# Spreading the softmax sums over the heads' rows by a 0/1 product on TensorE in four output projections

## The chip, the cores and the metric

One core of a Trainium2 chip runs the whole program in one launch. The metric is the device time of a launch in microseconds (us), as the median of several launches.

## The reference, cut to what matters

The program is eight residual stages over x of 4 batches x 1024 rows x 256 columns. Four of them hold a softmax attention with 16 heads of 16 columns, each followed by an output projection: the fifth stage (attn_a), the sixth and the eighth (the attention inside an MLP stage, ffn), and the seventh (attn_b). What the projection has to compute is, with the softmax written as exponentials and their sums:

```python
a = softmax(scores, axis=-1)                  # = e / sum(e)
out = einsum('bhij,bhjd->bhid', a, v)         # = einsum(e, v) / sum(e)
out = out.transpose(0, 2, 1, 3).reshape(b, s, 256)
x = x + out @ w_out + b_out                   # attn_a, attn_b
x = x + out @ o_w.T                           # ffn, no bias; an rmsnorm of the new x follows
```

The attention before it leaves two tensors in DRAM: `o_transposed` (4 batches x 256 rows, one row for each head and column, 1024 positions) with the sums not yet divided out, and `o_sums` (64 heads of all batches x 1024 positions).

## The kernel before, in words

Each stage is a block in which every engine runs its own program, with semaphores between them and a barrier at the end, so stages do not overlap. The change lies in one function, `project_out` (L2114), called four times: first for attn_a and third for attn_b with a bias, and second and fourth for the MLP stages, where VectorE (DVE) also sums the squares of every row for the norm that follows.

In the order of its queues:

- SyncE (SP) issues every DMA. It loads the sums of each of the 4 batches as 128 partitions x 128 (L2141), then the weight, the bias, and batch 0 of `o_transposed` as 128 partitions x 2 chunks x 1024 (L2147, 1 MB). When DVE has inverted the sums, it writes the inverses back to `o_sums` in DRAM (L2152). Then, for each batch, it waits for that write and reads the inverses again, each row repeated for the 16 rows of its head (L2159, two loads of 512 KB a batch), with the next batch of `o_transposed` ahead of them.
- DVE inverts the sums (L2176), adds the bias to two batches of x (L2172), and multiplies batch 0 with its inverses (`normalise`, two instructions of 128x1024 at L2167). In each round of the loop over the batches it normalises the next batch first, adds the bias to a later one, and then adds the product of this batch to x, a pair of 128-row tiles at a time (L2191), with two sums of squares (L2196) behind each in the MLP stages.
- TensorE (PE) waits for a normalised batch and multiplies it with the weight (L2222): 4 pairs of tiles, each pair 4 products of 128x256 (two tiles x two chunks of 128 rows) into one PSUM bank of 8. A float32 product of the program is two instructions in the profile: 16 products of a batch are the `x32` of a row.
- ScalarE (ACT) only takes the square root of the mean squares at the end of an MLP stage (L2209).

What sets the order around the change is these four programs as written out; there is no planner. The head stage ahead of it waits for its own stores, and the stage behind it starts when DVE has finished.

Of the kernel before, what the change touches and what calls it, by code (L numbers as in the profile page):

```python
# [8 lines left out]
ALU = mybir.AluOpType  # L9
ACT = mybir.ActivationFunctionType  # L10
AX = mybir.AxisListType

P = 128
B, S, D = 4, 1024, 256
NT = B * S // P
TB = S // P
DC = D // P
NEG = -1.0e30
GONE = -3.0e38
NH, HD = 16, 16  # L20
HC = P // HD
# [2092 lines left out]
def project_out(core, name, wout_dram, o_dram, *, target, out_bias=None, rinv=None):  # L2114

    nc = core.nc
    out_dram, sum_dram = o_dram
    with Stage(core, name) as st:
        wout = st.sb("wout", [P, DC, D])
        ot = st.sb("ot", [P, B, DC, S])  # L2120
        inverse = st.sb("inverse", [P, B, DC, S])
        sums = st.sb("sums", [P, B, P])
        if out_bias is not None:
            bias = st.sb("bias", [P, D])
        if rinv is not None:
            squares, root, eps, junk = st.sb("squares", [P, NT]), st.sb("root", [P, NT]), st.sb("eps", [P, 1]), st.sb("junk", [P, 2, D])
            squares_full, root_full = st.sem("squares_full"), st.sem("root_full")
        y = st.ps("y", [P, 8, 512])
        w_in, bias_in = st.sem("w_in"), st.sem("bias_in")
        sums_in, sums_inverted = [st.sem(f"sums_in{b}") for b in range(B)], st.sem("sums_inverted")  # L2130
        inverse_out, ot_in = [[st.sem(f"{n}{b}") for b in range(B)] for n in ("inverse_out", "ot_in")]
        ot_full, y_full, y_used = st.sem("ot_full"), st.sem("y_full"), st.sem("y_used")
        block = st.block()

        def heads_of(b):
            return sum_dram[b * NH:(b + 1) * NH, :]

        @block.sync
        def _(sp):
            for b in range(B):  # L2140
                sp.dma_start(sums[:, b, :], heads_of(b).rearrange("h (a t) -> (h a) t", t=P)).then_inc(sums_in[b], 16)  # L2141
            sp.dma_start(wout[:], wout_dram.rearrange("(c p) n -> p c n", p=P)).then_inc(w_in, 16)
            if out_bias is not None:
                sp.dma_start(bias[:], out_bias.partition_broadcast(P)).then_inc(bias_in, 16)

            def load_heads(b):
                sp.dma_start(ot[:, b], out_dram[b * D:(b + 1) * D, :].rearrange("(c p) t -> p c t", p=P)).then_inc(ot_in[b], 16)  # L2147

            load_heads(0)
            for b in range(B):  # L2150
                sp.wait_ge(sums_inverted, b + 1)
                sp.dma_start(heads_of(b).rearrange("h (a t) -> (h a) t", t=P), sums[:, b, :]).then_inc(inverse_out[b], 16)  # L2152
            for b in range(B):
                if b > 0:
                    load_heads(b)
                sp.wait_ge(inverse_out[b], 16)
                for c in range(DC):
                    rows = sum_dram[b * NH + c * HC:b * NH + (c + 1) * HC, :]
                    sp.dma_start(inverse[:, b, c, :],  # L2159
                                 rows.rearrange("h (o t) -> h o t", o=1).to_broadcast([HC, HD, S])).then_inc(ot_in[b], 16)  # L2160

        @block.vector
        def _(dve):
            def normalise(b):
                dve.wait_ge(ot_in[b], 16 * (1 + DC))
                for c in range(DC):
                    nc.vector.tensor_tensor(ot[:, b, c, :], ot[:, b, c, :], inverse[:, b, c, :], ALU.mult)  # L2167
                dve.drain().then_inc(ot_full, 1)

            def add_bias(b):  # L2170
                tv = target[:, b * TB:(b + 1) * TB, :]
                nc.vector.tensor_tensor(tv, tv, bias[:].rearrange("p (a d) -> p a d", a=1).to_broadcast([P, TB, D]), ALU.add)  # L2172

            for b in range(B):
                dve.wait_ge(sums_in[b], 16)
                nc.vector.reciprocal(sums[:, b, :], sums[:, b, :]).then_inc(sums_inverted, 1)  # L2176
            if out_bias is not None:
                dve.wait_ge(bias_in, 16)
                add_bias(0)
                add_bias(1)  # L2180
                dve.drain()
            normalise(0)
            for b in range(B):
                if b + 1 < B:
                    normalise(b + 1)
                if out_bias is not None and b + 2 < B:
                    add_bias(b + 2)
                for i in range(b * TB // 2, (b + 1) * TB // 2):
                    dve.wait_ge(y_full, i + 1)
                    tv = target[:, 2 * i:2 * i + 2, :]  # L2190
                    nc.vector.tensor_tensor(tv, y[:, i % 8, :].rearrange("p (t d) -> p t d", t=2), tv,  # L2191
                                            ALU.add).then_inc(y_used, 1)
                    if rinv is not None:
                        dve.drain()
                        for t in (2 * i, 2 * i + 1):
                            nc.vector.tensor_tensor_reduce(  # L2196
                                out=junk[:, t % 2, :], in0=target[:, t, :], in1=target[:, t, :], scale=1.0, scalar=0.0,
                                op0=ALU.mult, op1=ALU.add, accum_out=squares[:, t:t + 1])
            if rinv is not None:
                nc.vector.memset(eps[:], RMS_EPS)  # L2200
                dve.drain().then_inc(squares_full, 1)
                dve.wait_ge(root_full, 1)
                nc.vector.reciprocal(rinv[:], root[:])

        if rinv is not None:
            @block.scalar
            def _(act):
                act.wait_ge(squares_full, 1)
                nc.scalar.activation(root[:], squares[:], ACT.Sqrt, bias=eps[:], scale=1.0 / D).then_inc(root_full, 1)  # L2209

        @block.tensor
        def _(pe):
            pe.wait_ge(w_in, 16)
            for b in range(B):
                pe.wait_ge(ot_full, b + 1)
                for k in range(TB // 2):
                    i = b * TB // 2 + k
                    if i >= 8:
                        pe.wait_ge(y_used, i - 7)
                    for t in range(2):  # L2220
                        for c in range(DC):
                            last = nc.tensor.matmul(y[:, i % 8, t * D:(t + 1) * D],  # L2222
                                                    ot[:, b, c, (2 * k + t) * P:(2 * k + t + 1) * P], wout[:, c, :],
                                                    start=(c == 0), stop=(c == DC - 1))
                    last.then_inc(y_full, 1)

LO, HI = TOPK - 8, TOPK  # L2230
# [755 lines left out]
def build(nc, a, out, upto=99):  # L2986
    ctx = ExitStack()
    with ctx:
# [10 lines left out]
        def l1_ffn(name):  # L2999
            with Stage(core, name + "_rows") as st:  # L3000
                xn = st.sb("xn", [P, NT, D])
                rinv = st.sb("rinv", [P, NT])
                project_qkv(core, name + "_qkv", a["f_qkv"], qk_dram, v_dram, col_scale=a["n1"], normed=xn)
                softmax_heads(core, name + "_heads", qk_dram, v_dram, o_dram, causal=True)
                project_out(core, name + "_out", a["f_o"], o_dram, target=xn, rinv=rinv)
                mlp_gated_by_top2(core, name + "_mlp", xn, rinv, a["n2"], a["gate"], a["up"], a["down"])
# [7 lines left out]
            lambda: (project_qkv(core, "attn_a_qkv", a["a_qkv"], qk_dram, v_dram, bias=(a["a_bqk"], a["a_bv"])),  # L3014
                     softmax_heads(core, "attn_a_heads", qk_dram, v_dram, o_dram, causal=False),
                     project_out(core, "attn_a_out", a["a_out"], o_dram, target=core.x, out_bias=a["a_bout"])),
            lambda: l1_ffn("ffn3"),
            lambda: (project_qkv_conv(core, "attn_b_qkv", a["b_qkv"], qk_dram, v_dram,
                                      dict(taps=[a["tq"], a["tk"], a["tv"]], cos=a["cos"], sin=a["sin"],
                                           swap=a["swap"], gamma=a["gamma"], phase=a["phase"], theta=a["theta"])),  # L3020
                     topk_heads(core, "attn_b_heads", qk_dram, v_dram, o_dram,
                                dict(quantiles=a["quantiles"], ranks=a["ranks"])),
                     project_out(core, "attn_b_out", a["b_proj"], o_dram, target=core.x, out_bias=a["b_bias"])),
            lambda: l1_ffn("ffn4"),
        ]
# [90 lines left out]
```

## Time and profile before

| | us |
|---|---|
| time of the kernel, median of 3 runs | 6739.76 (6735.08 to 6742.66) |
| the profiled execution's own time | 6740.86 |
| its span in the profile | 6739.0 |
| TensorE busy | 5222.0 (77%) |
| VectorE busy | 4416.9 (66%) |
| ScalarE busy | 3619.5 (54%) |
| GpSimd busy | 1693.0 (25%) |
| mean granted TensorE clock, share of full speed | 0.864 |

The busy times are sums over stages that differ; they overlap across engines and do not say what a stage waits for. The windows of the projections and their timelines, further down, do.

### The profile page before, as it was taken

The page shows a single profiled execution, that of the slowest core. Times are in us where ns is not written, and L with a number is a line of the kernel's source. Part 1 is how long each engine was busy: PE and PEld are TensorE (multiplying, and loading weights), DVE is VectorE, ACT ScalarE, POOL GpSimd, SP SyncE. Part 2 cuts the span into 40 slices and gives each one's busy share as a digit, 9 for nine tenths or more (in the row PEclk, how much of TensorE's full clock was granted, in tenths as well). Part 3 has the DMA queues.
Part 4 walks back from the last instruction along what each step waited for, and adds up shares of the span by engine and source line. Part 5 has one row for each costly group of instructions (what it writes and reads, how often), then busy time and mean ns, then how long its engine had stood idle before and what let it go on. Part 6 is the DMA issues. An engine that isn't in the chain of part 4 may idle for free. (4 is left out here: it accounts for less than half of the span.)

```text
span 6739.0 us, 117323 instructions
## 1 busy us (share of the span) xinstructions
PE 5222.0 (77%) x33448; PEld 2979.2 (44%) x33513; DVE 4416.9 (66%) x10077; ACT 3619.5 (54%) x6958; POOL 1693.0 (25%) x5172
## 2 busy tenths in 40 slices
PE   7996678977997789979565666666666665799979
PEld 4684565843443534437332333333333333344456
DVE  5434794356775777742686888888888875777631
ACT  2132222213665246632236999999999992266622
POOL 0303003030000000000005766666667761000000
PEclk9898897988999889989786778778877777799989
DMA  2231002335443454420022111111111112544220
GB/s 91 94 111 47 0 0 79 115 101 127 76 71 70 147 88 74 73 72 1 22 83 61 33 35 33 35 34 33 35 33 34 35 26 69 161 67 77 51 68 26
DMA packets 322260, 419.06 MB, mean 62 GB/s; under 512 B 61665, under 2 KB 208994, under 8 KB 321570
## 3 DMA queue, kind: packets, MB, share of 16 engines
q1 hardware_dynamic: 309282, 377.45, 23.7%
q0 software_dynamic: 12288, 33.57, 1.6%
q8 instruction: 291, 4.77, 0.3%
q14 instruction: 399, 3.27, 0.2%
HBM read 257.57 MB, written 152.04 MB: 61 GB/s over the span
## 5 line engine op out<-in xcount | busy, mean ns | idle before, releaser
L2510 ACT ACTIVATE attn_b_heads_signs<-attn_b_heads_scores,attn_b_heads_at_now 128x256 bf16<-128x256 f32 (+6 forms) x1792 | 1464.6, 819 | 67.9 <-POOLq L2651 29.5
L2022 ACT ACTIVATE ffn_heads_pt<-ffn_heads_sct 128x1024 f32<-128x1024 f32 (+3 forms) x768 | 588.4, 810 | 355.4 <-PE ffn_heads_sct L1953 272.1
L2402 PE MATMUL attn_b_heads_sc<-attn_b_heads_ka,attn_b_heads_qa 96*128 96x512 bf16 (+3 forms) x768 | 319.2, 499 | 484.2 <-DVE attn_b_heads_scores L2689 375.0
L2075 DVE TENSOR_REDUCE ffn_heads_nmax<-ffn_heads_sc 128x1 f32<-128x512 f32 (+1 forms) x896 | 586.1, 688 | 150.5 <-PE ffn_heads_sc L1927 83.4
L1924 PE MATMUL ffn_heads_sc<-ffn_heads_ks,ffn_heads_qs 96*128 96x512 bf16 (+3 forms) x1536 | 484.7, 345 | 78.2 <-DMA ffn_heads_v<-v_rows 63.9
L2744 DVE MAX8 attn_b_heads_below<-attn_b_heads_sc 128x8 f32<-128x256 f32 (+6 forms) x448 | 371.0, 833 | 117.1 <-issue 82.8
L2689 DVE TENSOR_SCALAR_CACHE_REDUCE attn_b_heads_scores<-attn_b_heads_sc 128x128 f32<-128x128 f32 (+7 forms) x512 | 373.4, 757 | 91.6 <-PE attn_b_heads_sc L2405 76.0
L1949 PE MATMUL ffn_heads_sct<-ffn_heads_qs,ffn_heads_ks 99*128 99x512 bf16 (+3 forms) x1536 | 410.0, 329 | 8.9 <-ACT ffn_heads_pt L2022 8.1
L2721 DVE TENSOR_SCALAR_CACHE_REDUCE attn_b_heads_above<-attn_b_heads_scores,attn_b_heads_below 128x256 bf16<-128x256 f32 (+6 forms) x448 | 363.1, 872 | 44.2 <-POOL attn_b_heads_below L2628 42.5
L2022 ACT ACTIVATE attn_a_heads_pt<-attn_a_heads_sct 128x1024 f32<-128x1024 f32 (+3 forms) x384 | 297.5, 812 | 176.1 <-PE attn_a_heads_sct L1953 136.2
L2528 ACT ACTIVATE attn_b_heads_pt<-attn_b_heads_sct 128x512 f32<-128x512 f32 x576 | 333.6, 592 | 83.1 <-PE attn_b_heads_sct L2456 81.8
L2075 DVE TENSOR_REDUCE attn_a_heads_nmax<-attn_a_heads_sc 128x1 f32<-128x512 f32 (+1 forms) x448 | 296.4, 689 | 76.7 <-PE attn_a_heads_sc L1927 67.9
L2402 PEld LDWEIGHTS attn_b_heads_sc<-attn_b_heads_ka,attn_b_heads_qa 96*128 96x128 bf16 x768 | 59.3, 107 | 636.8 <-DVE attn_b_heads_scores L2689 496.8
L2510 ACT ACTIVATION_READ_ACCUMULATOR attn_b_heads_signs<-attn_b_heads_scores,attn_b_heads_at_now 128x1 f32 x1792 | 340.4, 190 | 0.0
L2467 PE MATMUL attn_b_heads_ov<-attn_b_heads_pt,attn_b_heads_v 128*32 128x128 f32 x4608 | 289.5, 288 | 60.8 <-ACT attn_b_heads_pt L2528 60.4
L2402 PE MATMUL attn_b_heads_sc<-attn_b_heads_kb,attn_b_heads_qb 96*128 96x512 bf16 (+3 forms) x704 | 243.0, 345 | 110.3 <-DVE attn_b_heads_below L2744 88.3
L1964 PE MATMUL ffn_heads_ov<-ffn_heads_pt,ffn_heads_v 128*32 128x512 f32 (+3 forms) x3072 | 327.0, 499 | 0.0
L1924 PEld LDWEIGHTS ffn_heads_sc<-ffn_heads_ks,ffn_heads_qs 96*128 96x128 bf16 x1536 | 149.8, 99 | 391.6 <-issue 184.1
L2618 POOL TENSOR_TENSOR attn_b_heads_part_of<-attn_b_heads_gap,attn_b_heads_minus_one 128x7 f32<-128x7 f32 x192 | 301.7, 1571 | 29.4 <-issue 3.3
L2449 PE MATMUL attn_b_heads_sct<-attn_b_heads_qb,attn_b_heads_kb 99*128 99x512 bf16 (+3 forms) x768 | 262.5, 385 | 37.5 <-ACT attn_b_heads_qb L2521 21.3
L2782 DVE TENSOR_SCALAR attn_b_heads_cut<-attn_b_heads_scores,attn_b_heads_kth 128x128 bf16<-128x128 f32 (+7 forms) x512 | 226.8, 514 | 93.5 <-issue 93.5
L1924 PE MATMUL attn_a_heads_sc<-attn_a_heads_ks,attn_a_heads_qs 96*128 96x512 bf16 (+3 forms) x768 | 239.6, 346 | 35.2 <-DMA attn_a_heads_v<-v_rows 27.4
(441 smaller groups left out, 12268.4 us busy)
## 6 DMA issues: line engine op xcount, KB each, us to landing
qk<-ffn_qkv_part SPq DMA_DIRECT2D x96, 256.0 KB, 2.5
ffn_heads_qs<-qk SPq DMA_DIRECT2D x192, 128.0 KB, 4.5
ffn_heads_ks<-qk SPq DMA_DIRECT2D x192, 128.0 KB, 6.9
ffn_xs<-rows_sorted SPq DMA_DIRECT2D x36, 512.0 KB, 4.2
products_sorted<-ffn_y SPq DMA_DIRECT2D x36, 512.0 KB, 3.2
v_rows<-ffn_qkv_vt SPq DMA_DIRECT2D x8, 2048.0 KB, 8.3
ffn_heads_v<-v_rows SPq DMA_DIRECT2D x32, 512.0 KB, 8.9
qk<-attn_a_qkv_part SPq DMA_DIRECT2D x48, 256.0 KB, 2.4
```

The source lines that it names most:

```text
L1924: last = nc.tensor.matmul(sc[:, bank, col:col + w], qs[0:QK_ROWS, 4 * slot + h, t * P:(t + 1) * P], ks[0:QK_ROWS, 4 * slot + h, k0:k0 + w] ...
L1949: last = nc.tensor.matmul(sct[:, p, h, 0:nb * P], ks[:, slot, kb * P:(kb + 1) * P], qs[:, slot, q * P:(q + nb) * P], start=True, stop=not has)
L1964: last = nc.tensor.matmul(ov[32 * h:32 * h + VW, (q % 4) * P:(q % 4 + nb) * P], v[:, (s - back) % RING, h, kb * VW:(kb + 1) * VW], pt[:, j ...
L2022: nc.scalar.activation(pt[:, j % PT, 2 * p:2 * p + 2, 0:nb * P], sct[:, p, :, 0:nb * P], ACT.Exp).then_inc(pt_full, 1)
L2075: last = nc.vector.tensor_reduce(flat[:, first:second + 1:step], sc[:, bank, 0:len(fill) * w].rearrange("p (n k) -> p n k", k=w), AX.X, AL ...
L2402: last = nc.tensor.matmul(sc[:, n % 2, lo:hi], q[:, t * P:(t + 1) * P], k[:, lo:hi], start=True, stop=not has and not more)
L2510: last = nc.scalar.activation(signs[:, OFF[t] - P:OFF[t + 1] - P], scores[:, h % 4, OFF[t]:OFF[t + 1]], ACT.Sign, bias=at_now[:, h % 4, 0, ...
L2528: nc.scalar.activation(pt[:, ((s - 4) * NCH + j) % PT, :], sct[:, n % SCT, :], ACT.Exp).then_inc(sct_done, 1)
L2618: g.tensor_tensor(part_of[:], gap[:, 1, :], minus_one[:, 0:BUSY], ALU.pow)
L2689: nc.vector.tensor_scalar(scores[:, s % 4, OFF[t]:OFF[t + 1]], sc[:, n % 2, 0:(t + 1) * P], 0.0, None, ALU.add, ALU.max, accum_out=largest ...
L2721: nc.vector.tensor_scalar(above[:, OFF[t] - P:OFF[t + 1] - P], tile(t), below[:, h4, i, 8:9], 0.0, ALU.is_ge, ALU.add, accum_out=count[:, ...
L2744: nc.vector.max(below[:, h4, i, 0:8], sc[:, n % 2, 0:(t + 1) * P]).then_inc(sc_free, 1)
```

## The change

The sums of all 64 heads are loaded once into one tile of 64 partitions x 1024 (256 KB) and inverted there by two instructions of 64x512. ACT makes a 0/1 matrix `heads` (64 x 64 heads x 16) from the identity. PE multiplies eight heads' columns of it (a stationary operand of 64 rows x 128 columns) with the inverted sums, 512 columns at a time, which puts the inverse of each head on its 16 rows in PSUM: two products for a chunk, four for a batch, sixteen for a stage. DVE reads them from PSUM when it normalises, one instruction for a chunk. `inverse` is now 4 PSUM banks and holds one batch; `y` keeps the other 4. PE fills the inverses of the next batch ahead of the products of this one. The write to `o_sums`, the repeated reads of it, and SP's waits are gone; `o_transposed` is loaded for all batches at once. The first bias addition now stands behind the first normalisation, and the others move by one batch.

```diff
-        inverse = st.sb("inverse", [P, B, DC, S])
-        sums = st.sb("sums", [P, B, P])
+        sums = st.sb("sums", [NHEADS, S])
+        heads = st.sb("heads", [NHEADS, NHEADS, HD])
...
-        y = st.ps("y", [P, 8, 512])
+        y = st.ps("y", [P, 4, 512])
+        inverse = st.ps("inverse", [P, DC, 2, 512])
...
         @block.sync
         def _(sp):
+            sp.dma_start(sums[:], sum_dram[:, :]).then_inc(sums_in, 16)
             for b in range(B):
-                sp.dma_start(sums[:, b, :], heads_of(b).rearrange("h (a t) -> (h a) t", t=P)).then_inc(sums_in[b], 16)
-            sp.dma_start(wout[:], wout_dram.rearrange("(c p) n -> p c n", p=P)).then_inc(w_in, 16)
-            if out_bias is not None:
-                sp.dma_start(bias[:], out_bias.partition_broadcast(P)).then_inc(bias_in, 16)
-
-            def load_heads(b):
                 sp.dma_start(ot[:, b], out_dram[b * D:(b + 1) * D, :].rearrange("(c p) t -> p c t", p=P)).then_inc(ot_in[b], 16)
-
-            load_heads(0)
+                if b == 0:
+                    sp.dma_start(wout[:], wout_dram.rearrange("(c p) n -> p c n", p=P)).then_inc(w_in, 16)
+                    if out_bias is not None:
+                        sp.dma_start(bias[:], out_bias.partition_broadcast(P)).then_inc(bias_in, 16)
+
+        @block.tensor
+        def _(pe):
+            def spread(b, c):
+                if b:
+                    pe.wait_ge(ot_full, (b - 1) * DC + c + 1)
+                lo = b * NH + c * HC
+                rows_of_head = heads[:, lo:lo + HC, :].rearrange("p h d -> p (h d)")
+                for half in range(2):
+                    if b == c == 0:
+                        pe.wait_ge(sums_inverted, half + 1)
+                    last = nc.tensor.matmul(inverse[:, c, half, :], rows_of_head, sums[:, half * 512:(half + 1) * 512],
+                                            start=True, stop=True)
+                last.then_inc(inverse_full, 1)
+
+            pe.wait_ge(heads_set, 1)
+            for c in range(DC):
+                spread(0, c)
             for b in range(B):
-                sp.wait_ge(sums_inverted, b + 1)
-                sp.dma_start(heads_of(b).rearrange("h (a t) -> (h a) t", t=P), sums[:, b, :]).then_inc(inverse_out[b], 16)
-            for b in range(B):
-                if b > 0:
-                    load_heads(b)
-                sp.wait_ge(inverse_out[b], 16)
-                for c in range(DC):
-                    rows = sum_dram[b * NH + c * HC:b * NH + (c + 1) * HC, :]
-                    sp.dma_start(inverse[:, b, c, :],
-                                 rows.rearrange("h (o t) -> h o t", o=1).to_broadcast([HC, HD, S])).then_inc(ot_in[b], 16)
+                if b + 1 < B:
+                    for c in range(DC):
+                        spread(b + 1, c)
+                if b == 0:
+                    pe.wait_ge(w_in, 16)
+                pe.wait_ge(ot_full, (b + 1) * DC)
+                for k in range(PAIRS):
+                    i = b * PAIRS + k
+                    if i >= 4:
+                        pe.wait_ge(y_used, i - 3)
+                    for t in range(2):
+                        for c in range(DC):
+                            last = nc.tensor.matmul(y[:, i % 4, t * D:(t + 1) * D],
+                                                    ot[:, b, c, (2 * k + t) * P:(2 * k + t + 1) * P], wout[:, c, :],
+                                                    start=(c == 0), stop=(c == DC - 1))
+                    last.then_inc(y_full, 1)
+
+        @block.scalar
+        def _(act):
+            nc.scalar.activation(heads[:], core.ident[0:NHEADS, 0:NHEADS].rearrange("p (h o) -> p h o", o=1)
+                                 .to_broadcast([NHEADS, NHEADS, HD]), ACT.Copy).then_inc(heads_set, 1)
+            if rinv is not None:
+                act.wait_ge(squares_full, 1)
+                nc.scalar.activation(root[:], squares[:], ACT.Sqrt, bias=eps[:], scale=1.0 / D).then_inc(root_full, 1)
 
         @block.vector
         def _(dve):
             def normalise(b):
-                dve.wait_ge(ot_in[b], 16 * (1 + DC))
+                dve.wait_ge(ot_in[b], 16)
                 for c in range(DC):
-                    nc.vector.tensor_tensor(ot[:, b, c, :], ot[:, b, c, :], inverse[:, b, c, :], ALU.mult)
-                dve.drain().then_inc(ot_full, 1)
+                    dve.wait_ge(inverse_full, b * DC + c + 1)
+                    nc.vector.tensor_tensor(ot[:, b, c, :], ot[:, b, c, :], inverse[:, c, :, :].rearrange("p a n -> p (a n)"),
+                                            ALU.mult).then_inc(ot_full, 1)
 
             def add_bias(b):
                 tv = target[:, b * TB:(b + 1) * TB, :]
                 nc.vector.tensor_tensor(tv, tv, bias[:].rearrange("p (a d) -> p a d", a=1).to_broadcast([P, TB, D]), ALU.add)
 
-            for b in range(B):
-                dve.wait_ge(sums_in[b], 16)
-                nc.vector.reciprocal(sums[:, b, :], sums[:, b, :]).then_inc(sums_inverted, 1)
+            dve.wait_ge(sums_in, 16)
+            for half in range(2):
+                part = sums[:, half * 512:(half + 1) * 512]
+                nc.vector.reciprocal(part, part).then_inc(sums_inverted, 1)
+            normalise(0)
             if out_bias is not None:
                 dve.wait_ge(bias_in, 16)
                 add_bias(0)
-                add_bias(1)
-                dve.drain()
-            normalise(0)
             for b in range(B):
                 if b + 1 < B:
                     normalise(b + 1)
-                if out_bias is not None and b + 2 < B:
-                    add_bias(b + 2)
-                for i in range(b * TB // 2, (b + 1) * TB // 2):
+                    if out_bias is not None:
+                        add_bias(b + 1)
+                    dve.drain()
+                for i in range(b * PAIRS, (b + 1) * PAIRS):
                     dve.wait_ge(y_full, i + 1)
                     tv = target[:, 2 * i:2 * i + 2, :]
-                    nc.vector.tensor_tensor(tv, y[:, i % 8, :].rearrange("p (t d) -> p t d", t=2), tv,
+                    nc.vector.tensor_tensor(tv, y[:, i % 4, :].rearrange("p (t d) -> p t d", t=2), tv,
...
-        @block.tensor
-        def _(pe):
-            pe.wait_ge(w_in, 16)
-            for b in range(B):
-                pe.wait_ge(ot_full, b + 1)
...
```

## Rows read from the trace of the kernel before

**Rows 1.** The page's first line.

```profile
span 6739.0 us, 117323 instructions
```

**Rows 2.** Busy time by window: the first two output projections. Columns are in the first line.

```profile
core 0: us, PE busy (x) PEld busy (x) DVE busy (x) ACT busy (x) POOL busy (x), PEclk, DMA share, GB/s
2161.30:2230.10 68.80, 33.74 (x128) 27.61 (x128) 31.85 (x32) 0.00 (x0) 0.00 (x0) 0.72 0.55 136
2929.30:2998.60 69.30, 30.80 (x128) 25.48 (x128) 35.50 (x94) 1.60 (x2) 0.00 (x0) 0.77 0.52 133
```

**Rows 3.** Timeline of the first one: start us, us, engine, line, operation, count, [idle before].

```profile
2161.37 1.80 SPq L2141 DMA_DIRECT2D attn_a_out_sums<-o_sums  x4
...
2163.30 3.39 DVE L2176 RECIPROCAL attn_a_out_sums<-attn_a_out_sums 128x128 f32<-128x128 f32 x4 [35.16 <-DMA attn_a_out_sums<-o_sums]
...
2186.16 2.36 DVE L2167 TENSOR_TENSOR attn_a_out_ot<-attn_a_out_ot,attn_a_out_inverse 128x1024 f32<-128x1024 f32 x2 [12.89 <-DMA attn_a_out_inverse<-o_sums]
...
2188.70 9.44 PE L2222 MATMUL attn_a_out_y<-attn_a_out_wout,attn_a_out_ot 128*128 128x256 f32 x32 [32.15 <-DVEq L2168]
...
2201.33 9.95 PE L2222 MATMUL attn_a_out_y<-attn_a_out_wout,attn_a_out_ot 128*128 128x256 f32 x32 [3.20 <-DVEq L2168]
...
2212.44 7.17 PE L2222 MATMUL attn_a_out_y<-attn_a_out_wout,attn_a_out_ot 128*128 128x256 f32 x32 [1.16 <-DVEq L2168]
...
2229.15 0.69 DVE L2191 TENSOR_TENSOR x<-attn_a_out_y,x 128x512 f32<-128x512 f32 x1 [1.03 <-PE attn_a_out_y L2222]
```

**Rows 4.** Timeline of the second one, an MLP stage's.

```profile
2929.36 1.80 SPq L2141 DMA_DIRECT2D ffn_out_sums<-o_sums  x4
...
2967.76 0.69 DVE L2191 TENSOR_TENSOR ffn_rows_xn<-ffn_out_y,ffn_rows_xn 128x512 f32<-128x512 f32 x1
...
2969.28 0.69 DVE L2191 TENSOR_TENSOR ffn_rows_xn<-ffn_out_y,ffn_rows_xn 128x512 f32<-128x512 f32 x1
...
2982.87 2.36 DVE L2167 TENSOR_TENSOR ffn_out_ot<-ffn_out_ot,ffn_out_inverse 128x1024 f32<-128x1024 f32 x2
...
2997.50 0.06 DVE L2200 MEMSET ffn_out_eps<- 128x1 f32 x1
```

**Rows 5.** Timeline of the third one.

```profile
5632.95 1.78 SPq L2141 DMA_DIRECT2D attn_b_out_sums<-o_sums  x4
...
5684.13 8.86 PE L2222 MATMUL attn_b_out_y<-attn_b_out_wout,attn_b_out_ot 128*128 128x256 f32 x32 [3.77 <-DVEq L2168]
...
5703.90 0.69 DVE L2191 TENSOR_TENSOR x<-attn_b_out_y,x 128x512 f32<-128x512 f32 x1 [1.03 <-PE attn_b_out_y L2222]
```

**Rows 6.** Timeline of the fourth one.

```profile
6403.58 1.80 SPq L2141 DMA_DIRECT2D ffn_out_sums<-o_sums  x4
...
6470.36 0.06 DVE L2200 MEMSET ffn_out_eps<- 128x1 f32 x1
```

**Rows 7.** DMA issues of the first one: KB each, us from issue to landing.

```profile
attn_a_out_wout<-in_a_out SPq DMA_DIRECT2D x1, 256.0 KB, 2.7
```

**Rows 8.** Groups by line and shape, DVE: count, busy us, mean ns.

```profile
L1012 DVE RECIPROCAL delta_norm<-delta_norm 128x1024 f32<-128x1024 f32 x1 | 6.6, 6553 | 0.1
...
L361 DVE TENSOR_TENSOR holo_t<-holo_kre,holo_ps 128x1024 f32<-128x1024 f32 x4 | 4.9, 1215 | 0.0
...
L2176 DVE RECIPROCAL attn_a_out_sums<-attn_a_out_sums 128x128 f32<-128x128 f32 x4 | 3.4, 909 | 35.2 <-DMA attn_a_out_sums<-o_sums 35.2
```

**Rows 9.** Timeline after the first one: weight loads between 128x512 f32 products.

```profile
2242.98 0.33 PEld L1229 LDWEIGHTS ffn_qkv_sc<-ffn_qkv_xt,ffn_qkv_wqkv 128*128 128x128 f32 x1 [0.52 <-issue]
...
2248.49 0.19 PEld L1229 LDWEIGHTS ffn_qkv_sc<-ffn_qkv_xt,ffn_qkv_wqkv 128*128 128x128 f32 x1 [0.24 <-issue]
```

**Rows 10.** Groups by line and shape, ACT.

```profile
L324 ACT ACTIVATE holo_qre<-holo_ps 128x1024 f32<-128x1024 f32 x4 | 4.1, 1017 | 0.0
```

**Rows 11.** DMA issues, 2999.4 to 3009 us: two loads sent back to back.

```profile
ffn_mlp_up_w<-in_up SPq DMA_DIRECT2D x1, 1024.0 KB, 5.5
ffn_mlp_down_w<-in_down SPq DMA_DIRECT2D x1, 1024.0 KB, 7.9
```

More of the change, by code:

```diff
@@ L2117, in project_out @@
     out_dram, sum_dram = o_dram
+    NHEADS = B * NH
     with Stage(core, name) as st:
@@ L2127, in project_out @@
             squares_full, root_full = st.sem("squares_full"), st.sem("root_full")
-        y = st.ps("y", [P, 8, 512])
[L2129 to L2132, printed above, removed]
+        y = st.ps("y", [P, 4, 512])
@@ L2133, in project_out @@
+        inverse = st.ps("inverse", [P, DC, 2, 512])
+        w_in, bias_in, sums_in = st.sem("w_in"), st.sem("bias_in"), st.sem("sums_in")
+        ot_in = [st.sem(f"ot_in{b}") for b in range(B)]
+        heads_set = st.sem("heads_set")
+        sums_inverted, inverse_full, ot_full = st.sem("sums_inverted"), st.sem("inverse_full"), st.sem("ot_full")
+        y_full, y_used = st.sem("y_full"), st.sem("y_used")
         block = st.block()
-        def heads_of(b):
-            return sum_dram[b * NH:(b + 1) * NH, :]
+        PAIRS = TB // 2
@@ L2203, in _ @@
                 nc.vector.reciprocal(rinv[:], root[:])
[L2205 to L2209, printed above, removed]
-        @block.tensor
-        def _(pe):
-            pe.wait_ge(w_in, 16)
-            for b in range(B):
-                pe.wait_ge(ot_full, b + 1)
[L2216 to L2225, printed above, removed]
 LO, HI = TOPK - 8, TOPK
```

## The prediction

> **What bounds the kernel now.** I read the page first, for the span [rows 1], then the windows of the four output projections, then their timelines. The change touches these four stages alone, and no stage overlaps another, so a microsecond that the end of one of them moves is a microsecond of the kernel. The windows [rows 2] show stages of 69 us in which neither engine is full: PE 31 to 34 us busy, DVE 32 to 35. What they wait for stands in the timeline [rows 3]: the sums' load is issued at 2161.37, and the first normalisation starts at 2186.16, 24.8 us later, held by the repeated reads of the inverses. PE starts the first batch's products at 2188.70 and the second's at 2201.33, 12.6 us apart, though a batch takes 7.17 at the full clock. So the first half is bound by the way through DRAM. The second half is not: in the MLP stages normalisation 3 starts with no idle time in front of it (the row at 2982.87), because DVE itself is the bound there, with 2.36 us and four steps of 1.52 (2967.76 to 2969.28) a batch, 8.4 in all [rows 4]. The idle time that goes is therefore not all gain; the whole stage has to be laid out anew.
>
> Stage lengths before, from the first load's issue to DVE's end: first 2229.15 + 0.69 - 2161.37 = 68.5; second 2997.50 - 2929.36 = 68.1; third 5703.90 + 0.69 - 5632.95 = 71.6; fourth 6470.36 - 6403.58 = 66.8 [rows 3 to 6]. Together 275.0.
>
> **The new stage, step by step** (t = 0 at the issue of the sums' load).
>
> Landing of the sums, one load of 256 KB. The nearest row is a load of 256 KB, 2.7 us [rows 7]; 64 KB took 1.93 (2163.30 - 2161.37) [rows 3]. This one reaches only 64 partitions, where the row's reached 128, and a 1 MB load is sent behind it, so I take 2.9, with bounds 1.9 and 3.5.
>
> A rule of the Trainium skill bears on this ("SBUF — State Buffer", section "Door 1: The DMA port swizzle"): a transfer's rate goes by the SBUF ports that its partitions reach, and partitions 0 to 63 reach half of them. No row of before shows it; by it an estimate would be 0.6 us more in each stage, 2.4 in all, on the side of slower.
>
> Reciprocals. DVE's cost goes by the elements of a partition, and the new tile uses half the partitions: 909 ns for 128 elements and 6553 for 1024 [rows 8] give 6.3 ns an element, so 512 take 0.91 + 384 x 0.0063 = 3.33 us. The first half is ready at 6.2, the second at 9.5. In total 6.7 us stand where 3.4 stood, and all of it is on the path.
>
> Products that spread. Weight loads between products of 512 float32 columns are 0.33 + 0.52 = 0.85 us apart at 1.2 GHz and 0.19 + 0.24 = 0.43 at 2.4 [rows 9]; a product of the program is two of these (16 products of a batch are the x32 of a row), so a spread product costs 1.71 or 0.86. I have no row with a stationary operand of 64 rows; if half the rows meant half the time, the sixteen would save 6.9 us a stage, if they cost a third more, 4.6 would be lost. I take the row's, which goes by columns, and these differ in neither. PE comes from idle here. Before, after 32 us of idle, the first batch took 9.44 instead of 7.17 us, that is 2.27 lost or 4.5 us at 1.2 GHz; the second took 9.95, 5.6 us at the lower level [rows 3]. So: the first half at 6.3 to 8.0, the second at 9.5 to 11.2, both at 1.2 GHz; chunk 1 from 11.2, at 1.2 GHz until 14.0, ends at 14.3. Bounds for the clock: 2.2 us less if it rises at once, 1.3 more if it takes 7.
>
> Normalisation from PSUM. A 128x1024 multiplication with one operand in PSUM took 1215 ns [rows 8], 1.18 is the step of the present pair: no change. Chunk 0 is done at 12.7, chunk 1 at 15.8. PE fills batch 1's inverses meanwhile: chunk 0 at 14.3 (its wait, for the first normalisation, is over at 12.7), chunk 1 at 16.0 (over at 15.8, a cover of only 0.2 us), done at 17.7.
>
> From there PE is the bound: per batch 4 x 0.86 = 3.4 for spreading and 7.17 less its drain, 6.83, for the products. Four batches of products and the inverses of batches 2 and 3: 17.7 + 27.3 + 6.8 = 51.9. DVE keeps up: in the MLP stages 2 x 1.2 + 4 x 1.52 = 8.5 a batch, with the bias 2.4 + 2.3 + 2.8 = 7.5, against PE's 10.3. DVE's end is 0.2 + 0.7 = 0.9 behind PE's in the bias stages, 52.8; in the MLP stages 0.2 + 1.52, 53.7.
>
> The waits added. PE's wait for `ot_full` ahead of a spread product holds all products behind it in its queue; for batches 2 and 3 the normalisation that it needs ends 4 us or more earlier (batch 1's at 20.5 with the bias, wanted at 24.6). DVE's wait for `inverse_full` holds the bias and the additions; pair 0 of batch 2 wants its y bank at 38.3, and it comes free at 32.4, so four banks instead of eight cost nothing. If that cover of 6 us went, it would be paid one for one. ACT's matrix is 64x1024, about 1.0 us by an ACT row of 1024 elements [rows 10]; even with a table load ahead of it it is there long before 6.3, on an engine with nothing else to do. SP's queue holds no wait any more.
>
> The loads of `o_transposed`. Two loads of 1 MB sent back to back landed at 5.5 and 0.5 + 7.9, so the second one needed 2.9 more [rows 11]. By that batch 0 is there at about 7, the others at 10, 13 and 16 (with weight and bias 17); they are wanted at 11.2, 16.1, 26.5 and 36.8. Even at the 136 GB/s of the present window [rows 2], 7.7 us a MB, they would be in at 12, 20, 27 and 35: 1 to 4 us late at first. The weight is wanted at 17.7.
>
> **The sum.** First 68.5 - 52.8 = 15.7; second 68.1 - 53.7 = 14.4; third 71.6 - 52.8 = 18.8; fourth 66.8 - 53.7 = 13.1; together 62.0. The profiled execution took 6740.9 (1.9 above its span), so it would take 6678.9; the median shown is 1.1 lower, hence **6678**. Its own bounds: all low ends (sums at 2.0, clock up early) save 2.4 a stage more, 6668; all high ones cost 2.1 a stage, 6686. Stages behind start at other moments against the clock's changes, which I put at up to 8 us either way: three times the 2.8 us that separate two batches of one stage at different clocks (9.95 and 7.17 [rows 3]).
>
> **Rivals.**
>
> *The clock falls in each batch.* In the third stage a batch took 8.86 instead of 7.17 after an idle gap of 3.77 us [rows 5]. If this happens four times a stage, each stage keeps 6.8 us of its gain: 6678 + 27 = 6705. For it: two of four batches there. Against: PE's gaps end at 9.5 here, the four waits are gone.
>
> *The clock stays at the mean of the present window*, 0.72 and 0.77 [rows 2]. A stage has 8.7 us (9.6 with squares) in which PE does not matter and 16 x 0.86 + 4 x 6.83 = 41 us of PE at full clock, and 3.1 lost to the first rise. At 0.72 it takes 8.7 + 57 = 65.6, at 0.77 9.6 + 53 = 62.8: gains 2.9 + 6.0 + 5.3 + 4.0 = 18, 6722. Against it: that mean contains the idle stretches, which are at the lower level.
>
> *Slower: PE becomes the bound at 1.2 GHz.* The new stage has 41 us of PE at full clock where the old one has 27; at half the clock 8.7 + 82 = 90.7 against 68.5: 23 us lost a stage, about 6830. It decides at a clock share of 41 / (68.5 - 8.7) = 0.69 in the first stage, 0.65 in the third, 0.70 to 0.72 in the MLP stages. Against it: every batch of before got 7.17 as soon as it ran 5 us.
>
> *The gain is hidden anyway.* If the DMA of batch 0 were the true bound (1 MB at 136 GB/s behind sums), each stage would be up to 4 us longer: 6694. That DMA needs no DRAM round trip any more, so it is inside the range.
>
> **Chances.** The forecast, 6664 to 6696, 0.72. Clock falls in each batch, 6697 to 6712: 0.16. Mean of the window, 6722: 0.06, a third of it within 0.2%. Slower by the clock: 0.03. The rest, 0.03, is a mechanism I don't see that eats the gain. The range 6662 to 6704 holds the first case and half of the second. 0.2% of the time, 13.5 us, is what a measurement of this kernel can tell from no change; faster by more than that 0.92, within it 0.04, slower 0.04.
>
> **What would show it.** In the first projection: the second reciprocal ends 9.5 us after the sums' issue and each takes 3.3; the spread products stand 0.43 us apart an instruction from the second batch on; batches of products start 10.3 us apart with under 0.5 us of idle PE between; DVE waits for PE and not for DMA; stage lengths 52.8 and 53.7. The forecast is wrong if PE's rows are at 0.85 us past the first 14 us (clock), if a normalisation waits for `o_transposed` (DMA), or if PE waits for DVE between batches (coupling).

## The result

The changed kernel takes 6712.19 us (median of 6 runs, 6709.63 to 6717.85), the kernel before 6741.89 (6735.08 to 6760.04); the ratio is 0.9958, 95% interval 0.9947 to 0.9970. It is faster by 30 us, half of the 62 that were forecast, and 8 us above the end of the range.

**Profile after.** The span is 6709.3 us, 29.7 less than before [rows 1]. The lengths of the four projections, measured as in the prediction, and what is left of the span:

| | first | second | third | fourth | together | rest of the span |
|---|---|---|---|---|---|---|
| before | 68.5 | 68.1 | 71.6 | 66.8 | 275.0 | 6464.0 |
| forecast | 52.8 | 53.7 | 52.8 | 53.7 | 213.0 | as before |
| after | 60.3 | 61.2 | 61.8 | 61.7 | 245.0 | 6464.3 |

So in this pair of profiles the whole gain lies in the projections, and the whole shortfall too. (The rest of the span agrees within 0.3 us here; over all the profiles below it varies by 10.) The first one in windows (columns as in rows 2):

```profile
core 0: us, PE busy (x) PEld busy (x) DVE busy (x) ACT busy (x) POOL busy (x), PEclk, DMA share, GB/s
2154.70:2161.90 7.20, 0.00 (x1) 0.04 (x1) 3.50 (x2) 1.06 (x1) 0.00 (x0) 0.50 0.72 233
2161.90:2165.00 3.10, 2.04 (x2) 0.47 (x2) 3.06 (x1) 0.00 (x0) 0.00 (x0) 0.50 0.95 358
2165.00:2177.20 12.20, 12.19 (x14) 4.50 (x14) 5.86 (x4) 0.00 (x0) 0.00 (x0) 0.50 0.42 169
2177.20:2180.50 3.30, 3.30 (x9) 2.64 (x9) 3.13 (x2) 0.00 (x0) 0.00 (x0) 0.52 0.00 0
2180.50:2186.00 5.50, 5.50 (x27) 4.58 (x26) 2.39 (x5) 0.00 (x0) 0.00 (x0) 1.00 0.01 3
2186.00:2196.60 10.60, 10.60 (x41) 7.29 (x41) 7.29 (x7) 0.00 (x0) 0.00 (x0) 1.00 0.00 0
2196.60:2214.40 17.80, 17.71 (x73) 13.50 (x72) 10.13 (x12) 0.00 (x0) 0.00 (x0) 1.00 0.00 0
```

In the third window, PE is busy for 12.19 of 12.20 us and its granted clock is 0.50, which is 1.2 GHz. It reaches 1.00 only in the fifth, 15.5 us after the continuous work began. From then on PE is hardly ever idle and stays at 2.4 GHz. Over the whole lengths of the four projections the granted clock is 0.79, 0.79, 0.77 and 0.78. The timeline of the same projection, which answers to [rows 3] (L2159 are the spread products, L2179 the products with the weight):

```profile
2154.73 0.58 SPq L2141 DMA_DIRECT2D attn_a_out_sums<-o_sums  x1
2154.75 1.06 ACT L2186 ACTIVATE attn_a_out_heads<-ident 64x1024 f32<-64x1024 f32 x1 [4.20 <-PEq L76]
...
2158.40 6.55 DVE L2208 RECIPROCAL attn_a_out_sums<-attn_a_out_sums 64x512 f32<-64x512 f32 x2 [36.92 <-DMA attn_a_out_sums<-o_sums]
...
2161.90 2.04 PE L2159 MATMUL attn_a_out_inverse<-attn_a_out_sums,attn_a_out_heads 64*128 64x512 f32 x2 [12.01 <-DVE attn_a_out_sums L2208]
...
2165.01 12.31 PE L2159 MATMUL attn_a_out_inverse<-attn_a_out_sums,attn_a_out_heads 64*128 64x512 f32 x14 [1.07 <-DVE attn_a_out_sums L2208]
...
2170.54 1.22 DVE L2198 TENSOR_TENSOR attn_a_out_ot<-attn_a_out_ot,attn_a_out_inverse 128x1024 f32<-128x1024 f32 x1 [2.12 <-PE attn_a_out_inverse L2159]
...
2177.26 8.68 PE L2179 MATMUL attn_a_out_y<-attn_a_out_wout,attn_a_out_ot 128*128 128x256 f32 x32
...
2185.87 3.70 PE L2159 MATMUL attn_a_out_inverse<-attn_a_out_sums,attn_a_out_heads 64*128 64x512 f32 x8
...
2189.49 7.17 PE L2179 MATMUL attn_a_out_y<-attn_a_out_wout,attn_a_out_ot 128*128 128x256 f32 x32
...
2200.23 14.08 PE L2179 MATMUL attn_a_out_y<-attn_a_out_wout,attn_a_out_ot 128*128 128x256 f32 x64
...
2214.34 0.69 DVE L2222 TENSOR_TENSOR x<-attn_a_out_y,x 128x512 f32<-128x512 f32 x1 [1.03 <-PE attn_a_out_y L2179]
```

The two reciprocals take 6.55 us together and the matrix on ACT 1.06. The fourteen instructions of the spread products from the second half on take 12.31 us, 0.86 apart; the eight from batch 2 on, at 2185.87, take 3.70, 0.43 apart. The first batch with the weight still takes 8.68 us, the next 7.17. DVE's second normalisation waits for PE (2.12 us), and no normalisation for a transfer. Of the third projection, to be held against [rows 5], and of the fourth, against [rows 6]:

```profile
5616.57 0.55 SPq L2141 DMA_DIRECT2D attn_b_out_sums<-o_sums  x1
...
5627.25 12.31 PE L2159 MATMUL attn_b_out_inverse<-attn_b_out_sums,attn_b_out_heads 64*128 64x512 f32 x14 [1.07 <-DVE attn_b_out_sums L2208]
...
5639.49 9.81 PE L2179 MATMUL attn_b_out_y<-attn_b_out_wout,attn_b_out_ot 128*128 128x256 f32 x32
```

```profile
6379.41 0.55 SPq L2141 DMA_DIRECT2D ffn_out_sums<-o_sums  x1
...
6441.10 0.06 DVE L2231 MEMSET ffn_out_eps<- 128x1 f32 x1
```

The first batch of the third takes 9.81 us, the worst of the four (8.68, 8.36, 9.81, 9.16). The sums' loads, in the view of one tile (the MLP stages', with the time to landing):

```profile
L2141 SPq DMA_DIRECT2D ffn_out_sums<-o_sums x2: 551/554/556, 2912.8 to 6379.4; - x2
...
DMA to landing us min/median/max: 4.0/4.0/4.0
```

### The profile page after: what moved, and what is told of

Its sections match the earlier page's. It is cut to its first block and busy times, and to the rows that moved or that the text cites. A ratio compares the mean times of both kernels' runs of the same rounds, so it can differ in the third digit from the quotient of the medians.

```text
span 6709.3 us, 117597 instructions
## 1 busy us (share of the span) xinstructions
PE 5300.5 (79%) x33640; PEld 3003.9 (45%) x33641; DVE 4430.6 (66%) x10069; ACT 3623.7 (54%) x6962; POOL 1689.4 (25%) x5172
## 5 line engine op out<-in xcount | busy, mean ns | idle before, releaser
L2409 PEld LDWEIGHTS attn_b_heads_sc<-attn_b_heads_ka,attn_b_heads_qa 96*128 96x128 bf16 x768 | 59.6, 107 | 637.1 <-DVE attn_b_heads_scores L2696 498.6
L2456 PE MATMUL attn_b_heads_sct<-attn_b_heads_qb,attn_b_heads_kb 99*128 99x512 bf16 (+3 forms) x768 | 262.8, 386 | 38.6 <-ACT attn_b_heads_qb L2528 22.5
```

The lines of the kernel that those rows point to most:

```text
L2409: last = nc.tensor.matmul(sc[:, n % 2, lo:hi], q[:, t * P:(t + 1) * P], k[:, lo:hi], start=True, stop=not has and not more)
```

## The experiments

All of them start from the changed kernel. A product sums over the partitions of its two operands, and each partition takes one row of PE's array: 64 for a spread product (`64*128` in the lines above), 128 for a product with the weight (`128*128`). The theory was **A: the clock does not rise while the products use 64 rows of the array, however dense they are**; the rivals **B: the many zeros of the 0/1 matrix keep it down**, and **C: the gap between the two reciprocals' halves does**.

**128 rows (e1_rows128).**

```diff
-        sums = st.sb("sums", [NHEADS, S])
-        heads = st.sb("heads", [NHEADS, NHEADS, HD])
+        sums = st.sb("sums", [P, S])
+        heads = st.sb("heads", [P, NHEADS, HD])
...
+            nc.gpsimd.memset(sums[NHEADS:P, :], 1.0).then_inc(ones_set, 1)
...
+            nc.scalar.activation(heads[:], core.ident[:, 0:NHEADS].rearrange("p (h o) -> p h o", o=1)
+                                 .to_broadcast([P, NHEADS, HD]), ACT.Copy).then_inc(heads_set, 1)
```

Rows 64 to 127 of the 0/1 matrix are zero, since the first 64 columns of the identity are zero there.

> The changed kernel with the spread products over 128 rows instead of 64: rows 64 to 127 of the 0/1 matrix are zero and those of the sums tile are 1.0, so the values are the same. Theory A (the clock does not rise while products use 64 rows of the array, whatever their columns): the clock rises about 4.5 us after the second half's product begins, as in the kernel before; the seven products of the start take 9 us instead of 12.3, the first batch 7.2 instead of 8.4 to 9.8, each projection is 4.5 to 7 us shorter (55 to 57 us), and the program 18 to 28 us faster than the changed kernel's 6712. Theory B (it is the zeros in the 0/1 matrix): even more zeros, so nothing moves, 6712. Theory C (the gap between the two halves restarts it): nothing moves.

Measured: 6689.7 us in one run. The granted clock of PE, and the timeline of the first projection:

```profile
core 0: us, PE busy (x), PEclk, DMA share, GB/s
2165.50:2170.00 4.50, 4.42 (x5) 0.50 1.03 422
2170.00:2174.00 4.00, 4.00 (x10) 0.95 0.21 83
```

```profile
2165.58 8.66 PE L2164 MATMUL attn_a_out_inverse<-attn_a_out_sums,attn_a_out_heads 128*128 128x512 f32 x14 [1.07 <-DVE attn_a_out_sums L2214]
...
2174.08 7.07 PE L2185 MATMUL attn_a_out_y<-attn_a_out_wout,attn_a_out_ot 128*128 128x256 f32 x32
...
2184.42 7.07 PE L2185 MATMUL attn_a_out_y<-attn_a_out_wout,attn_a_out_ot 128*128 128x256 f32 x32
```

The same fourteen instructions take 8.66 us instead of 12.31 (8.37 to 9.30 over the four projections, against 12.31 in each of the four), the first batch 7.07 instead of 8.68. The clock is 0.50 for the first 4.5 us and then rises, as in the kernel before. The reciprocals, the gap and the values are those of the changed kernel. The four projections are 54.1, 55.4, 53.9 and 55.6 us, together 219.0: 26.0 of the 32 that were missing. A holds; B and C, by which nothing would have moved, fall.

The rows show a second term. Batches start 10.34 us apart here (2174.08 to 2184.42), in the changed kernel 10.74 (2189.49 to 2200.23); the forecast had 10.3. Going to and fro between a stationary operand of 64 rows and one of 128 costs 0.4 us a batch. The weight loads (PEld) show where. In the changed kernel, from the last spread product to the first with the weight:

```profile
2188.55 0.19 PEld L2159 LDWEIGHTS attn_a_out_inverse<-attn_a_out_sums,attn_a_out_heads 64*128 64x128 f32 x1 [0.24 <-issue]
2189.49 6.77 PEld L2179 LDWEIGHTS attn_a_out_y<-attn_a_out_wout,attn_a_out_ot 128*128 128x128 f32 x32 [0.76 <-DVE attn_a_out_ot L2198]
```

and with 128 rows throughout:

```profile
2183.56 0.19 PEld L2164 LDWEIGHTS attn_a_out_inverse<-attn_a_out_sums,attn_a_out_heads 128*128 128x128 f32 x1 [0.24 <-issue]
2183.99 0.19 PEld L2185 LDWEIGHTS attn_a_out_y<-attn_a_out_wout,attn_a_out_ot 128*128 128x128 f32 x1 [0.24 <-issue]
```

The first load of 128 rows starts 0.94 us after the one before it instead of 0.43; on the way from 128 rows to 64, 0.1 us comes back. The profile names a normalisation on DVE as what the load waited for, but the last one that PE has to wait for there had ended at 2178.6.

**No zeros (e2_dense).**

```diff
-                                 .to_broadcast([NHEADS, NHEADS, HD]), ACT.Copy)
+                                 .to_broadcast([NHEADS, NHEADS, HD]), ACT.Identity, bias=core.ln_eps[0:NHEADS, :])
```

> The changed kernel with 64 rows as it is, but 1e-5 added to every element of the 0/1 matrix, so that no operand is zero (the inverses are off by that much). Theory A (64 rows): the clock stays at 1.2 GHz through the seven products at the start, 12.3 us as in the changed kernel, projections 60 to 62 us, time 6712. Theory B (zeros): the clock rises after some 4.5 us, projections 55 to 57 us, time about 6690.

Measured: 6713.3 us in one run, projections 242.7 together. Its timeline:

```profile
2166.92 12.31 PE L2159 MATMUL attn_a_out_inverse<-attn_a_out_sums,attn_a_out_heads 64*128 64x512 f32 x14 [1.08 <-DVE attn_a_out_sums L2208]
...
2179.16 9.51 PE L2179 MATMUL attn_a_out_y<-attn_a_out_wout,attn_a_out_ot 128*128 128x256 f32 x32
```

12.31 us again, to the last digit, and a slow first batch behind it. Whether the small elements are zero or 1e-5 does not matter; B falls once more. The sum of the projections is 2.3 us less than in the changed kernel, because the sums' loads landed 1.0 us earlier in all and the first batches were 1.1 us shorter; both differ about as much between two profiles of the changed kernel itself.

**PE kept busy ahead (e3_warm).**

```diff
                     if b == c == 0:
+                        if half:
+                            for _ in range(8):
+                                nc.tensor.matmul(y[:, 3, 0:P], core.ident[:], core.ident[:], start=True, stop=True)
                         pe.wait_ge(sums_inverted, half + 1)
...
+            for _ in range(22):
+                nc.tensor.matmul(y[:, 3, 0:P], core.ident[:], core.ident[:], start=True, stop=True)
             pe.wait_ge(heads_set, 1)
```

> The changed kernel with 22 products of 128x128 float32 (identity by identity, into a PSUM bank that is not yet used) at the start of each projection while PE waits for the inverses, and 8 more between the first and the second half. They change no result. Theory A (64 rows do not count): the clock is up by the first spread product, but falls back within the 12 us of 64-row products or their first few, so part of the 5.5 to 8 us is saved: projections 56 to 60 us. Theory C (only the idle time ahead and the gap keep the clock down): it is up at the first spread product and stays, the seven products take 6.2 instead of 12.3 us and the first batch 7.2, projections 52 to 54 us, time about 6680. If identity products do not raise the clock either, nothing moves, which speaks for theory B.

Measured: 6674.8 us in one run, projections 52.8, 53.6, 52.7 and 54.4, together 213.6.

```profile
2160.07 7.36 PE L2167 MATMUL attn_a_out_y<-ident 128*128 128x128 f32 x44 [4.89 <-PEq L76]
...
2170.40 6.27 PE L2162 MATMUL attn_a_out_inverse<-attn_a_out_sums,attn_a_out_heads 64*128 64x512 f32 x14
```

The products of identity by identity, with 128 rows and nearly all zeros, raise the clock, and then fourteen instructions of 64 rows take 6.27 us. C as the cause fell with the 128 rows, but this time is the one that I gave for C, and not the one under A: the 64-row products did not let the clock fall. A has to be put more narrowly. They do not raise it; whether they hold it was asked next.

**Holding (e7_hold).**

```diff
+            for _ in range(24):
+                pe.wait_ge(sums_inverted, 1)
+                nc.tensor.matmul(inverse[:, 1, 0, :], heads[:, HC:2 * HC, :].rearrange("p h d -> p (h d)"), sums[:, 0:512],
+                                 start=True, stop=True)
             for c in range(DC):
                 spread(0, c)
```

> e3_warm with 24 more 64-row spread products, each written over by a later one, between the raised clock and the first real one. They tell whether 64-row products hold a raised clock or let it fall. Holding: 48 instructions 0.43 us apart, 20.5 us, and each projection is 20 to 21 us longer than in e3_warm, time about 6757. Letting it fall as in idle time: after some 4 to 7 us the distance goes to 0.85 us, the stretch takes some 35 us and stays slow until 128-row products come, time about 6820.

Measured: 6764.5 us in one run; the projections are 73.6 to 75.0 us, 20.5 to 21.4 more than in e3_warm.

```profile
2157.17 7.54 PE L2167 MATMUL attn_a_out_y<-ident 128*128 128x128 f32 x44 [4.88 <-PEq L76]
...
2164.64 20.86 PE L2171 MATMUL attn_a_out_inverse<-attn_a_out_sums,attn_a_out_heads 64*128 64x512 f32 x48
```

48 instructions in 20.86 us, 0.43 apart to the end. So 64-row products hold a raised clock for over 20 us, and the same products, as dense, do not raise a lowered one within 12.

**The sums over 128 partitions (e4_128part).** Partition 2h + a holds half a of head h, which is the order in DRAM. It gives the products 128 rows and does away with one reciprocal.

```diff
-        sums = st.sb("sums", [NHEADS, S])
-        heads = st.sb("heads", [NHEADS, NHEADS, HD])
+        sums = st.sb("sums", [P, 512])
+        heads = st.sb("heads", [P, 2, NHEADS, HD])
...
-            sp.dma_start(sums[:], sum_dram[:, :]).then_inc(sums_in, 16)
+            sp.dma_start(sums[:], sum_dram.rearrange("h (a t) -> (h a) t", a=2)).then_inc(sums_in, 16)
...
-                rows_of_head = heads[:, lo:lo + HC, :].rearrange("p h d -> p (h d)")
                 for half in range(2):
...
+                    rows_of_head = heads[:, half, lo:lo + HC, :].rearrange("p h d -> p (h d)")
...
-            for half in range(2):
-                part = sums[:, half * 512:(half + 1) * 512]
-                nc.vector.reciprocal(part, part).then_inc(sums_inverted, 1)
+            nc.vector.reciprocal(sums[:], sums[:]).then_inc(sums_inverted, 1)
```

> The sums are laid over 128 partitions (two for each head, 512 positions each), loaded by one transfer and inverted by one reciprocal of 128x512; the 0/1 matrix has 128 rows, one pattern for each half. Expected by all theories: the load lands about 2.8 us after its issue instead of 3.7 to 4.1, and one reciprocal of 3.3 us replaces two, together 4.3 us a projection; two copies of 2.1 us on ACT stay hidden. By theory A the clock rises as well, 5 us more: projections about 51 to 52 us, time about 6673. By B or C only the 4.3 us: projections 56 to 57 us, time about 6695.

Measured: 6666.4 us (4 runs), ratio to the kernel before 0.9888 (0.9871 to 0.9904); projections 51.4, 52.3, 50.9 and 51.1, together 205.7. The projections are those of theory A; the time is 7 us under its 6673, because the rest of the span was the shortest of all profiles, 6458.5.

```profile
2154.04 0.38 SPq L2141 DMA_DIRECT2D attn_a_out_sums<-o_sums  x1
...
2156.78 3.35 DVE L2207 RECIPROCAL attn_a_out_sums<-attn_a_out_sums 128x512 f32<-128x512 f32 x1 [35.98 <-DMA attn_a_out_sums<-o_sums]
...
2160.28 9.98 PE L2157 MATMUL attn_a_out_inverse<-attn_a_out_sums,attn_a_out_heads 128*128 128x512 f32 x16 [11.07 <-DVE attn_a_out_sums L2207]
```

One reciprocal of 128x512 takes 3.35 us, as one of 64x512 does: the number of partitions costs DVE nothing. The load, in the view of the MLP stages' tile:

```profile
DMA to landing us min/median/max: 2.6/2.6/2.6
```

2.6 us against 4.0 for the same 256 KB with the same 1 MB load behind them. The wait behind another transfer is the same in both, so the 64 partitions and the rows of 4 KB instead of 2 are what differs; no run tells these two apart.

**Both together (e5_128part_warm).** e4_128part with 17 products of identity by identity at the start of PE's program.

> The kernel with the sums over 128 partitions (e4_128part: 50.9 to 52.3 us a projection, 6666.4 us) plus 17 products of identity by identity at the start of each projection, while PE waits for the sums, which change no result. The clock should be up when the first spread product starts: by the rows of e4_128part the first 16 instructions take 9.98 us where the full clock needs 7.0, so 2.5 to 3 us a projection and 10 to 12 in all, 6655. The rival: PE was never the bound there, because DVE waits for something else first; then nothing moves, 6666.

Measured: 6664.0 us (4 runs), ratio 0.9891 (0.9874 to 0.9907); projections 48.6, 49.4, 48.4 and 49.9, together 196.3.

```profile
2154.59 5.42 PE L2162 MATMUL attn_a_out_y<-ident 128*128 128x128 f32 x34 [4.88 <-PEq L76]
...
2157.27 3.35 DVE L2209 RECIPROCAL attn_a_out_sums<-attn_a_out_sums 128x512 f32<-128x512 f32 x1 [35.98 <-DMA attn_a_out_sums<-o_sums]
...
2160.78 7.10 PE L2157 MATMUL attn_a_out_inverse<-attn_a_out_sums,attn_a_out_heads 128*128 128x512 f32 x16 [0.77 <-DVE attn_a_out_sums L2209]
```

The sixteen spread instructions take 7.10 instead of 9.98 us, and the projections are 9.4 us shorter together, a little less than the 10 to 12 expected. The program is not at the 6655 expected: it is 2.4 us shorter than e4_128part, and since the two ran on different chips the ratios to the kernel before are the fairer comparison, 0.9891 and 0.9888, which do not differ.

**Timed side by side** (one chip; the kernel before at 6739.2):

> The changed kernel once more, beside the next three on one chip, for the total of each step: 6712, projections 245 us together.

> e1_rows128 timed: 6690, that is 26 us of projections less than the changed kernel, give or take the 5 us by which the rest of the program differs between the profiles so far.

> e4_128part timed again beside e5_128part_warm: 6666 if the single profiles speak for the mean; its rest of the program was 7 us shorter than e5's in the profiles (6458.5 against 6465.6). If that was chance, it is nearer 6672.

> e5_128part_warm timed again. Its projections are 9.4 us shorter than e4_128part's in the profiles. If the difference in the rest of the program was chance, it is about 9 us faster than e4_128part; if warm products cost the stages behind them something, it is 2 us or less.

| | median us (runs) | ratio to before, 95% | projections | rest of the span |
|---|---|---|---|---|
| changed kernel (e8) | 6714.1 (5) | 0.9960, 0.9946 to 0.9974 | 244.8 | 6467.5 |
| 128 rows (e9) | 6689.5 (4) | 0.9930, 0.9914 to 0.9947 | 219.1 | 6466.4 |
| sums over 128 partitions (e10) | 6668.7 (4) | 0.9894, 0.9878 to 0.9911 | 205.7 | 6463.2 |
| and PE kept busy ahead (e11) | 6664.9 (4) | 0.9891, 0.9874 to 0.9907 | 196.0 | 6464.6 |

The sum of the four projections repeats within 0.3 us, a single one within 2.0. The rest of the span does not: over all profiles it lies between 6458.5 and 6468.9, and a step of the projections is therefore seen in the whole time only to some 7 us. The 128 rows are 25.7 us in the projections and 24.6 in the medians; the sums over 128 partitions are 13.4 and 20.8. The last step is 9.7 us in the projections and 3.8 in the medians, with intervals that overlap, so whether it makes the program faster is not shown, nor whether the warm products cost the stages behind them something. The stretch between the third and the fourth projection was 705.6 and 711.2 us long with them, 705.1 and 704.8 without, and 697.4 to 705.7 in all the other profiles; two of these, e3_warm (699.8) and e7_hold (698.9), have warm products as well, so the profiles show no such cost.

## Why the prediction was wrong, by its steps

The steps of the first projection, in us from the issue of the sums' load:

| | forecast | measured | error added |
|---|---|---|---|
| sums landed | 2.9 | 3.7 | 0.8 |
| second reciprocal done | 9.5 | 10.2 | -0.1 |
| inverses of batches 0 and 1 done, first batch begins | 17.7 | 22.5 | 4.1 |
| first batch done | 24.6 | 31.1 | 1.7 |
| last product done | 51.9 | 59.6 | 1.2 |
| DVE's end | 52.8 | 60.3 | -0.2 |

**The step that failed** is the one on the products that spread, and in it the sentence that they would be at 1.2 GHz until 14.0. That length, 4.5 us, came from rows of products with 128 rows [rows 3] and was carried over to products with 64. The same paragraph asked whether 64 rows change the count of columns, and there it was right: 0.86 and 0.43 us an instruction, as in [rows 9]. It did not ask whether they change the clock. They do: 1.2 GHz through all fourteen instructions and the first 3 us of the batch behind them, which is the sign that the prediction itself had named, rows at 0.85 us past the first 14. e1_rows128 puts the price at 26.0 us of the 32 missing, 3.2 of it for the 0.4 us at each of two batches of a stage (0.8 of the 1.2 in the table's last row but one), and so 22.8 for the clock, 5.7 a stage; my bound for the clock, 1.3 us a stage, was over four times too small. The 0.4 us stood in no term of the sum. How long the first batch behind the spread products stays slow differs by chance: 8.36 to 9.95 us over three profiles of four projections each.

**The landing** was sized too small by 0.8 to 1.1 us a projection, 4 in all: 3.7 and 4.0 where I took 2.9, above my bound of 3.5. The estimate by the rule of the Trainium skill ("SBUF — State Buffer", section "Door 1: The DMA port swizzle"), 0.6 us more for 64 partitions, agrees in sign with e4_128part, where 128 partitions took 2.6 or 2.7; the measured difference is 1.0 to 1.4 and holds the longer rows as well. Taken into the sum, that estimate would have made it 6680. The size differs by profile: over all of them the load landed in 3.3 to 4.5 us on 64 partitions and in 2.6 to 2.8 on 128. Of the 6.0 us that e1_rows128 still lacks to the forecast, the landing is about 3.

**Right** were the reciprocals (3.33 forecast, 3.32 measured), the normalisation from PSUM (1.22), ACT's matrix (1.06, hidden), the loads of `o_transposed` (9.6 us to landing in the middle, none waited for), the four banks of `y` (PE never waits for a bank), and the statement that PE is the bound from the second batch on. With 128 rows the distance of batches was 10.34 as laid out. That e3_warm's projections sum to 213.6 against my 213.0 is luck: its sums landed 0.7 us late and its batches stood 10.73 apart, and what made up for both is a clock that was up before the work began, where the forecast had it rise within. The sum of the bounds was not right either: the low ends of landing and clock are 3.1 us a stage and not 2.4, the high ones 1.9 and not 2.1, so 6666 to 6686; the measured 6712 lies above both.

**The rivals.** The clock that falls in each batch did not come: after its rise it stays at 1.00. Its 6705 was the number nearest to 6712, so its nearness is luck. The clock at the mean of the old window gave 6722, from shares of 0.72 and 0.77 all through; the granted clock was 0.50 at first and 1.00 later, 0.77 to 0.79 in the mean. Slower by the clock had the right mechanism, PE bound at 1.2 GHz, but for the whole stage; its condition, a share under 0.65 to 0.72, was not met. Hidden by the DMA of batch 0 did not come, since no normalisation waited for a transfer. The rest of the program, allowed 8 us either way, moved by 0.3 in the profiled pair.

## What to carry to other kernels

When TensorE work is put where the engine has been idle, price it at 1.2 GHz and ask what will raise the clock: here products with a stationary operand of 64 rows ran 12.3 us without doing so, the same products padded to 128 rows, with zeros in the stationary operand, took 8.7, and 22 and 8 products with no use, issued while the engine waited, took it to 6.3. Such products are worth it only as far as the stage gets shorter: 9.7 us of shorter projections in e11 were not seen for certain in the whole time. A tile of 64 partitions cost in three ways here, in the load (3.3 to 4.5 us against 2.6 to 2.8), on VectorE (two instructions of 3.3 us for one) and in the clock; lay small tables out over all 128. And sum idle time only for the part of a stage where nothing else is the bound: in the windows of [rows 2] PE is idle for 35 and 38.5 us, and the best kernel here (e11) made the two stages 20.0 and 18.6 us shorter.

## What the runs showed of the hardware that I had not expected

- 64-row float32 products did not raise TensorE's clock (0.50 through 12.2 us in which the engine was busy for 12.19; 12.31 us for the fourteen instructions in all twelve projections of the changed kernel, its repeat and e2_dense), but held a raised one (48 instructions in 20.86 us at 0.43 us). No experiment made a longer stretch of them at the lower clock, or varied the number of rows between 64 and 128 or the type.
- 22 products of an identity with itself raised it (the fourteen instructions behind them took 6.27 us), so zeros did not keep it down, in the stationary operand or in the moving one; filling the zeros of a 64-row operand changed nothing (12.31 us both times).
- A change between stationary operands of 64 and of 128 rows cost together 0.4 us for the way there and back (batches 10.74 against 10.34 us apart).
- The rest of an unchanged program varied by 10 us between profiles (6458.5 to 6468.9).
